# A fused attention and expert layer: early output bias, x in three parts, matmul fillers and a new stage order

## The edit

The bias row is no longer padded with zeros in a cleared tile and multiplied by ones. It is loaded into all 128 partitions from ScalarE's queue, second in it, and multiplied by a matrix of 1/128. The gate and up weights move to the queue of SyncE, behind x. x comes in three parts (batches 0 and 1, 2 and 3, 4 to 7) and not two. Fillers are matmuls of the identity and not transposes: eleven at the start, four before the first transpose, one before the first query, two before the second transpose of probabilities. The lists of all engines are put in a new order: the queries and scores of batches 0 to 2 stand together, six batches have their values added before the first gate product, and some waits of TensorE for other engines' counts are new or moved. The last batch's result has its own semaphore.

```diff
             sp.dma_start(x_all[:, 0:2 * BT, :], x_dram[:, 0:2 * BT, :]).then_inc(x_first_in, 16)
-            sp.dma_start(x_all[:, 2 * BT:TILES, :], x_dram[:, 2 * BT:TILES, :]).then_inc(x_rest_in, 16)
-            sp.wait_ge(vector_set, 1)
-            sp.dma_start(bo_pad[0:1, :], bo).then_inc(bo_in, 16)
+            sp.dma_start(x_all[:, 2 * BT:4 * BT, :], x_dram[:, 2 * BT:4 * BT, :]).then_inc(x_next_in, 16)
+            sp.dma_start(x_all[:, 4 * BT:TILES, :], x_dram[:, 4 * BT:TILES, :]).then_inc(x_rest_in, 16)
+            sp.dma_start(gate_up[:, :, :], gate_up_t.rearrange("d (a h) -> d a h", a=2)).then_inc(gate_up_in, 16)
             sp.dma_start(down_w[:, :, :], down_t.rearrange("(c p) d -> p c d", p=P)).then_inc(down_in, 16)
...
             act.dma_start(attn_sb[:, :], attn_w).then_inc(attn_in, 16)
-            act.dma_start(gate_up[:, :, :], gate_up_t.rearrange("d (a h) -> d a h", a=2)).then_inc(gate_up_in, 16)
+            act.dma_start(bo_wide[:, :], bo.broadcast_to([P, D])).then_inc(bo_in, 16)
             act.dma_start(router_w[:, :], router_t).then_inc(router_in, 16)
...
-                pe.wait_ge(ident_set, 2)
                 for _ in range(count):
-                    nc.tensor.transpose(banks[b][:, 0:P], ident[:, :], ident[:, :])
+                    nc.tensor.matmul(banks[b][:, 0:P], ident[:, :], ident[:, :], start=True, stop=True)
...
-                nc.tensor.matmul(banks[b][:, 0:D], ones[:, :], bo_pad[:, :], start=True, stop=False)
+                nc.tensor.matmul(banks[b][:, 0:D], mean_of[:, :], bo_wide[:, :], start=True, stop=False)
...
-            warm_up(14, 0)
-            m_product(1)
-            vo_product(2)
+            pe.wait_ge(ident_set, 2)
+            warm_up(7, 0)
+            warm_up(4, 1)
+            vo_product(1)
+            m_product(2)
             out_bias_product(3)
             q_bias_product(4)
+            warm_up(4, 5)
             pe.wait_ge(xn_by_vector, 1)
             turn_xn(0, 5)
+            warm_up(1, 6)
             query(0, 6)
-            value(0, 7)
             pe.wait_ge(xn_by_vector, 2)
-            turn_xn(1, 0)
-            scores(0, 2)
-            query(1, 1)
-            value(1, 4)
+            turn_xn(1, 7)
             pe.wait_ge(xn_by_vector, 3)
-            turn_xn(2, 5)
-            turn_probs(0, 3)
+            turn_xn(2, 0)
+            scores(0, 1)
+            query(1, 2)
+            query(2, 4)
+            value(0, 5)
             scores(1, 6)
-            query(2, 7)
-            attend(0, 0)
-            value(2, 2)
-            scores(2, 1)
-            turn_probs(1, 5)
-            attend(1, 4)
+            scores(2, 7)
+            value(1, 0)
+            value(2, 3)
+            turn_probs(0, 2)
+            warm_up(2, 4)
+            turn_probs(1, 4)
+            attend(0, 1)
...
+            attend(4, 3)
...
+            attend(5, 6)
+            logits(3, 7)
+            pe.wait_ge(xs_lo_ready, 1)
+            scores(6, 1)
+            turn_xs(1, 0)
...
+            gate_and_up(0, 0, 6)
...
+            down_last(7, 2, 1, 7)
+            down_rest(6, 6)
+            down_last(7, 3, 1, 7)
```

More of the change, by code:

```diff
@@ L216, in store @@
                 d = i - SORTED
-                sp.wait_ge(y_done, d + 1 if i < LAST else d + BT)
+                if i < LAST:
+                    sp.wait_ge(y_done, d + 1)
+                else:
+                    sp.wait_ge(last_y_done, BT)
                 sp.dma_start(out_dram[:, tiles_of(i), :], y_all[:, tiles_of(d), :]).then_inc(out_stored, 16)
@@ L440, in _ @@
[L440 to L443, removed]
+            keep_q(1, 2)
+            keep_q(2, 4)
+            exponents(0, 1)
+            keep_vo(0, 5)
+            keep_vo(1, 0)
+            exponents(1, 6)
+            keep_probs(0, 2)
+            exponents(2, 7)
+            keep_probs(1, 4)
+            keep_vo(2, 3)
+            keep_xn(3, 5)
+            keep_probs(2, 0)
+            normalise1(4)
+            normalise1(5)
@@ L454, in _ @@
-            tanh_of_gate(0, 2, 6)
+            keep_q(5, 7)
+            keep_xm(0, 0)
+            keep_xm(1, 4)
+            keep_xm(2, 5)
+            exponents(3, 2)
+            act.wait_ge(scored, 3)
+            keep_q(6, 3)
+            tanh_of_top(0)
+            keep_vo(5, 1)
+            exponents(4, 6)
+            keep_probs(3, 4)
+            keep_xn(7, 7)
+            exponents(5, 0)
+            tanh_of_top(1)
+            tanh_of_top(2)
+            keep_vo(6, 1)
+            weigh_xm(0)
@@ L455, in _ @@
+            keep_probs(4, 3)
+            keep_probs(5, 0)
+            keep_vo(7, 6)
+            round_xs(0, 1)
+            act.wait_ge(scored, 4)
+            keep_q(7, 7)
             keep_xm(3, 0)
[L456 to L459, removed]
+            weigh_xm(1)
             weigh_xm(2)
-            exponents(5, 0)
-            tanh_of_top(3)
-            round_xs(2, 7)
-            exponents(6, 2)
-            act.wait_ge(scored, 4)
@@ L483, in _ @@
-            tanh_of_gate(2, 2, 2)
-            tanh_of_gate(2, 3, 4)
-            keep_probs(7, 6)
+            keep_unrouted(0, 2)
+            keep_unrouted(1, 4)
+            round_xs(1, 0)
+            round_xs(2, 3)
+            keep_unrouted(2, 5)
+            tanh_of_gate(0, 0, 6)
+            tanh_of_top(3)
+            keep_xm(4, 4)
+            weigh_xm(3)
+            tanh_of_gate(0, 1, 5)
+            keep_xm(5, 0)
+            exponents(6, 1)
+            round_xs(3, 7)
+            tanh_of_gate(0, 2, 3)
@@ new lines, in _ @@
+            tanh_of_gate(0, 3, 0)
+            keep_unrouted(3, 4)
+            tanh_of_gate(1, 0, 1)
+            exponents(7, 2)
+            tanh_of_gate(1, 1, 7)
+            tanh_of_gate(1, 2, 4)
+            tanh_of_gate(1, 3, 6)
+            tanh_of_gate(2, 0, 5)
+            tanh_of_gate(2, 1, 2)
+            tanh_of_gate(2, 2, 3)
+            tanh_of_gate(2, 3, 0)
+            tanh_of_gate(3, 0, 1)
+            tanh_of_gate(3, 1, 6)
+            keep_probs(6, 5)
+            keep_probs(7, 2)
@@ L486, in _ @@
+            tanh_of_gate(3, 2, 1)
+            tanh_of_gate(3, 3, 2)
+            keep_xm(6, 1)
             tanh_of_top(4)
             tanh_of_top(5)
+            keep_xm(7, 7)
+            weigh_xm(4)
+            keep_unrouted(4, 1)
+            weigh_xm(5)
+            round_xs(4, 2)
+            keep_unrouted(5, 6)
+            round_xs(5, 7)
             tanh_of_top(6)
[L489 to L492, removed]
+            tanh_of_gate(4, 0, 1)
@@ new lines, in _ @@
+            tanh_of_gate(4, 2, 5)
+            round_xs(6, 6)
+            weigh_xm(7)
+            keep_unrouted(6, 2)
+            tanh_of_gate(4, 3, 7)
+            keep_unrouted(7, 4)
+            tanh_of_gate(5, 0, 0)
+            round_xs(7, 1)
+            tanh_of_gate(5, 1, 6)
+            tanh_of_gate(5, 2, 2)
+            tanh_of_gate(5, 3, 4)
+            tanh_of_gate(6, 0, 1)
+            tanh_of_gate(6, 1, 7)
+            tanh_of_gate(6, 2, 0)
+            tanh_of_gate(6, 3, 6)
+            tanh_of_gate(7, 0, 2)
@@ L542, in moments1 @@
             def moments1(i):
-                dve.wait_ge(x_first_in if i < 2 else x_rest_in, 16)
+                dve.wait_ge(x_first_in if i < 2 else x_next_in if i < 4 else x_rest_in, 16)
                 for t in range(BT):
@@ L730, in _ @@
-            row_maxima(2, 1)
             normalise1(3)
             mean_shift1()
-            later_constants()
             row_inverse(2)
-            add_attention(1, 4)
+            add_attention(0, 1)
+            moments2(0)
+            add_attention(1, 6)
+            moments2(1)
+            add_attention(2, 7)
             normalise2(0)
-            moments2(1)
-            row_maxima(3, 3)
+            moments2(2)
             normalise2(1)
+            normalise2(2)
+            row_maxima(3, 2)
@@ L740, in _ @@
+            row_maxima(4, 6)
             top_logit(0, 7)
-            add_attention(2, 4)
             rule_out_others(0, 7)
-            moments2(2)
+            row_inverse(3)
+            row_maxima(5, 0)
             weight_of_expert(0)
[L745 to L748, removed]
+            top_logit(1, 5)
+            rule_out_others(1, 5)
+            top_logit(2, 3)
+            row_inverse(4)
+            rule_out_others(2, 3)
@@ L749, in _ @@
+            add_attention(3, 6)
+            row_inverse(5)
+            moments2(3)
             weight_of_expert(1)
+            weight_of_expert(2)
+            normalise2(3)
             rest_of_xs(0, 1)
[L751 to L760, removed]
@@ L795, in _ @@
[L795 to L802, removed]
[L803 to L808 removed]
+            add_attention(4, 3)
+            moments2(4)
+            add_attention(5, 6)
@@ new lines, in _ @@
+            top_logit(3, 7)
+            moments2(5)
+            normalise2(4)
+            rest_of_xs(1, 0)
+            rest_of_xs(2, 3)
+            normalise2(5)
+            weight_of_expert(3)
+            rule_out_others(3, 7)
```

(251 more changed lines are left out.)

362 lines of the change are left out of this document (55 added, 307 removed).

## The computation

```python
x = x + attn(layernorm(x))            # q, k, v, softmax(q k / sqrt(128)) v, w_out, + b_out
h = layernorm(x).reshape(-1, 128)
logits = h @ gate_w.T
top_v, sel = max(logits), argmax(logits)
out = 0
for e in range(8):
    xs = h * (sigmoid(top_v) * (sel == e))[:, None]
    g, u = xs @ w_gate[e].T, xs @ w_up[e].T
    out = out + (u * silu(g)) @ w_down[e].T
x = x + out.reshape(8, 256, 128)
```

## Baseline

| what | before |
| --- | --- |
| median time of three runs (lowest to highest) | 98.2 us (97.75 to 98.32) |
| time of the profiled execution | 97.62 us |
| span of the profiled execution | 95.8 us |
| TensorE matmul busy | 87.0 us (91%) |
| VectorE busy | 67.0 us (70%) |
| ScalarE busy | 51.7 us (54%) |
| TensorE share of the chain that ended last | 84% |
| share of that chain waiting for the load of the output bias | 7% |

### Its profile

The page is one execution under the profiler, slowest core; times in us unless marked ns, Lnnn a source line. Parts: engine busy times, 40 slices in busy tenths (PEclk is TensorE's granted clock), DMA queues, the critical chain, the costliest instruction groups (busy, mean ns, idle before and its releaser), DMA issues.

```text
span 95.8 us, 2003 instructions
## 1 busy us (share of the span) xinstructions
PE 87.0 (91%) x664; PEld 81.3 (85%) x664; DVE 67.0 (70%) x269; ACT 51.7 (54%) x156; POOL 16.3 (17%) x34
## 2 busy tenths in 40 slices
PE   3953699996999999999999999999999999999980
PEld 3943587795899899999999999999999999999970
DVE  3190842989939939888658999379889589785650
ACT  1410253976999887897892445088754534532000
POOL 6142038019130303000003610000300000000000
PEclk9999555999999999999999999999999999999998
DMA  2998000000000000000100000011000010000033
GB/s 19 351 311 196 0 0 0 0 0 3 0 7 0 3 0 0 7 0 0 55 0 0 7 3 0 0 55 55 7 0 3 0 55 0 7 0 0 3 109 109
DMA packets 5228, 3.28 MB, mean 34 GB/s; under 512 B 353, under 2 KB 4962, under 8 KB 5218
## 3 DMA queue, kind: packets, MB, share of 16 engines
q1 hardware_dynamic: 4786, 2.36, 8.8%
q10 hardware_dynamic: 432, 0.79, 2.8%
HBM read 2.10 MB, written 1.05 MB: 33 GB/s over the span
## 4 chain that ended last, share of the span: by engine, by line
PE 84%; DMA 7%; DVE 2%; ACT 2%; issue 1%; DVEq 0%; ACTq 0%
PE bank L1009 15%; PE bank L941 8%; PE bank L998 8%; PE bank L999 8%; PE bank L1000 8%; PE bank L958 8%; DMA bo_pad<-in_bo 7%; PE bank L913 6%; PE bank L922 4%; PE bank L996 4%; PE bank L949 4%; PE bank L934 4%; PE bank L970 3%; PE bank L977 2%; ACT probs L340 1%
## 5 line engine op out<-in xcount | busy, mean ns | idle before, releaser
L392 ACT ACTIVATE tanh_g<-bank 128x256 f32<-128x256 f32 x32 | 12.3, 386 | 15.8 <-PE bank L1000 14.7
L998 PE MATMUL bank<-xs_hi,gate_up_lo 128*128 128x256 f32 x64 | 20.7, 323 | 0.0
L1000 PE MATMUL bank<-xs_hi,gate_up_hi 128*128 128x256 f32 x64 | 17.9, 280 | 0.0
L999 PE MATMUL bank<-xs_lo,gate_up_hi 128*128 128x256 f32 x64 | 17.9, 280 | 0.0
L1009 PE MATMUL bank<-down_w,hid_t 128*128 128x128 f32 x128 | 16.7, 277 | 0.0
L1009 PEld LDWEIGHTS bank<-down_w,hid_t 128*128 128x128 f32 x128 | 15.5, 192 | 0.1
L681 DVE SCALAR_TENSOR_TENSOR silu<-tanh_g,bank 128x256 f32<-128x256 f32 x32 | 12.6, 414 | 2.9 <-ACT tanh_g L392 2.6
L998 PEld LDWEIGHTS bank<-xs_hi,gate_up_lo 128*128 128x128 f32 x64 | 12.3, 192 | 0.3
L691 DVE SCALAR_TENSOR_TENSOR hid_t<-bank,silu 128x256 f32<-128x256 f32 x32 | 12.3, 418 | 0.1
L999 PEld LDWEIGHTS bank<-xs_lo,gate_up_hi 128*128 128x128 f32 x64 | 12.2, 190 | 0.0
L1000 PEld LDWEIGHTS bank<-xs_hi,gate_up_hi 128*128 128x128 f32 x64 | 12.0, 188 | 0.0
(11 more groups left out here) (100 smaller groups left out, 159.7 us busy)
## 6 DMA issues: line engine op xcount, KB each, us to landing
out_x<-y_all SPq DMA_DIRECT2D x8, 128.0 KB, 1.8
x_all<-in_x SPq DMA_DIRECT2D x1, 768.0 KB, 7.7
gate_up<-in_gate_up_t ACTq DMA_DIRECT2D x1, 512.0 KB, 5.0
attn_sb<-in_attn_w ACTq DMA_DIRECT2D x1, 257.5 KB, 3.4
x_all<-in_x SPq DMA_DIRECT2D x1, 256.0 KB, 4.1
down_w<-in_down_t SPq DMA_DIRECT2D x1, 256.0 KB, 6.1
router_w<-in_router_t ACTq DMA_DIRECT2D x1, 4.0 KB, 5.2
bo_pad<-in_bo SPq DMA_DIRECT2D x1, 0.5 KB
```

Source lines behind the costliest of these rows:

```text
L392: nc.scalar.activation(tanh_g[:, z % DEEP, :], banks[b][:, 0:SEQ], ACT.Tanh, scale=0.5).then_inc(tanh_done, 1)
L998: nc.tensor.matmul(half, w_lo, xs_hi[:, d, :], start=(which == 1), stop=False)
L999: nc.tensor.matmul(half, w_hi, xs_lo[:, d, :], start=False, stop=False)
L1000: last = nc.tensor.matmul(half, w_hi, xs_hi[:, d, :], start=False, stop=True)
```

## Timing with the edit

Faster: a run takes 5.0% less time than it did.

| | before | after |
| --- | --- | --- |
| median (lowest to highest), four runs each | 98.19 us (97.75 to 98.32) | 93.04 us (92.64 to 93.97) |
| time of the profiled execution | 97.62 us | 93.01 us |
| span of the profiled execution | 95.8 us | 91.2 us |
| TensorE matmul busy | 87.0 us (91%) | 86.1 us (94%) |
| chain that ended last: TensorE, DMA | 84%, 7% | 91%, none |

The change takes 5.0% off: the ratio is 0.9496, with a 95% interval of 0.942 to 0.9573.

The account below looks back on a forecast made before the run. TensorE was taken as the bound, busy almost without a break from about 24 to 92.6 us, with gains ahead of it: 3 + 2.8 + 1 - 0.5 - 2.5 = 3.8 us, so 98.2 becomes about 94.4 us, range 91.3 to 97.8.

Parts of the forecast that it names:

- The early bias, 3 us: Start of the chain: with the bias early, the first transpose of tokens starts near 7.4 us, not 10.4: about 3 us won.
- The clock, 2.8 us: Chain up to 17 us: about 5.6 us run at clock 0.50; a clock kept up, mostly by matmul fillers, gives 2.8 us.
- The order, charged with 2.5 us of new waits: Attention part: six batches pass before the first gate product, leaving less TensorE work to hide behind; 2.5 us of waits charged.
- The rival by which ScalarE and VectorE bound the attention phase: Attention phase: TensorE waits 6 us or more, its clock falls again, about 100 us; slower by over 1% had chance 0.09.
- the short waits for ScalarE: Before 24 us: TensorE's short waits for ScalarE, counted as 1 us to be won.
- The fillers behind the weight products: Fillers placed behind the weight products, charged as 0.5 us of added time.

## Review

### Why the prediction was right, and where it was not

**The main cause.** In the traces of the change TensorE's clock no longer falls to its half level (0.50, 1.2 GHz) in the first batches, and the new order is what turns that into time. From the first query to the attention product of the second batch the kernel before took 11.71 us and the changed one 9.80, with 0.66 us more work in it; the first query itself came 1.68 us earlier. In a repeat of the changed kernel on another chip (95.24 us, before there 98.51) the first query came at 11.75 us, hardly earlier than the 11.83 of before, and the span was still 3.0 us shorter: 1.92 us in the same stretch and 1.0 behind it. No part does this alone: on the chips of the experiments the loads and fillers in the old order gave a ratio of 0.9838, the order alone 0.9915, and all together 0.9604: 4.0% where the two add up to 2.5% (by the medians of all runs 3.3% and 2.5%). The intervals of the two, added, reach 3.6%, so the times by themselves hardly show more than a sum; the traces show the interplay. In the old order a full clock shortened that stretch only from 11.71 to 10.84 us, because TensorE then stood waiting for ScalarE and VectorE, busy for 3.2 of every 4 us. In the new order, with three batches under way, the same stretch takes 12.06 us at a clock of 0.50 up to about 18 us and 9.79 us at full clock.

**Time and direction.** Forecast were 94.4 us, from 91.3 to 97.8; measured were 93.04 us, and on another chip 95.24 us with 98.51 before. The place was right: the gain lies ahead of 24 us, and the part behind the second batch's attention moved by 1.01 us, of which 0.66 is work that had been done earlier.

**The early bias, 3 us.** The step said that the first transpose of tokens would start near 7.4 us. It started at 8.99 us and not at 10.44, so 1.45 us were won. The wait for the bias did go, but the normalised tokens were no longer made from 6.79 us on: eleven filler matmuls hold back the weight products, VectorE waits 0.86 us for one of them, and its list puts the moments of two further batches first and not of one. The tokens came at 8.37 us. The step took one side of a two-sided wait from the old trace and held it fixed, while the change moves it. The load is also not early in every run: with the same kernel the bias landed at 6.2 us in one trace and at 8.2 us in another, where VectorE also waited 0.60 us for the second part of x, and the span followed (91.2 and 92.8 us).

**The clock, 2.8 us.** The step said that 5.6 us of work at half clock would take half the time. The mechanism was right and its condition was missing: the gain supposes that TensorE's own work is the limit there. Of the 5.6 us about 4.4 (1.19 + 0.21 + 0.85 + 0.43 + 1.72 in the chain of before) lie behind the start of the first query, so 2.2 us should have come out of the stretch from there to the second batch's attention. In the old order, with the new loads and fillers, 0.87 us came out. In the new one 2.27 us came out (12.06 us with the loads and fillers of before, 9.79 with the new ones).

**What holds the clock.** The forecast gave it to the fillers. With none of them, in the new order and with the new loads, the traced query still takes 1.19 us, its time at half clock, and the kernel 96.73 us; which of them are needed, the eleven at the start or the seven later, was not tried. And they are not enough: with order and fillers kept and the loads of before put back, TensorE waited 2.76 us between fillers, the clock averaged 0.54 in the stretch from 8 to 12 us, and that execution took 97.97 us (the median of ten was 97.2, and five lay between 95.3 and 96.7). In a trace of the changed kernel with a wait of 1.70 us the matmuls kept full rate. Between these two traces the bias lands 0.82 us later, and the span is 3.4 us longer, with 3.16 us of them ahead of the first query: a later load can cost more than its own delay. That TensorE's clock goes down after a pause is what the Trainium skill says in "TensorE: Matmul & The Clock Gate", section "HAM oscillation"; its example has longer pauses than the 2.70 us after which it fell in the kernel before, and here the measurement decides.

**Matmuls, not transposes, as fillers.** With each matmul replaced by two transposes the kernel took 95.19 us, beside 95.24 for the change itself on another chip, with spreads of 4.6 and 1.7 us, so nothing of the gain is shown to come from the kind. The windows of the identity tile's instructions in that kernel (stretch, busy of TensorE, of its weight load and of GpSimd, clock, DMA share, GB/s) hold transposes alone, and until 5.3 us TensorE does nothing else:

```profile
3.50:4.00 0.50, 0.50 (x4) 0.50 (x4) 0.00 (x0) 1.00 1.08 338
4.00:4.50 0.50, 0.50 (x5) 0.50 (x4) 0.00 (x0) 1.00 0.89 245
4.50:5.00 0.50, 0.50 (x7) 0.50 (x6) 0.00 (x0) 1.00 0.47 106
```

From 4.5 us on they go faster, 7 to half a microsecond and not 4 or 5. The Trainium skill says in "TensorE: Matmul & The Clock Gate", "Part 4: PE-mode transpose", that the full clock does not engage for transposes; here the measurement differs, and it decides.

**The order, charged with 2.5 us of new waits.** This step failed in its sign. From 24 to 32 us TensorE is busy for 7.97 of 8 us with six batches in attention, as it was before (7.96), and after 8.7 us it waits 0.7 us in all. I had read ScalarE's 7.74 of 8 us as a limit about to bind; it went down to 7.44. The rival by which ScalarE and VectorE bound the attention phase, for about 100 us, did not come true either. At full clock, with the loads and the fillers in place on either side, the order takes 1.05 us off the stretch from the first query to the second batch's attention and 1.04 off the rest, 2.1 us of both; at half clock it is worth 0.5 us of both together, in the profiled executions (11.71 + 72.26 against 12.06 + 71.4). The two errors, 1.55 us too much for the bias and at least 2.5 us too little for the order, partly cancelled in the sum of 3.8 us; that it came near the measured time is in part luck.

**The small terms.** For the short waits for ScalarE 1 us was forecast; they went from 0.7 + 0.8 to 0.5 + 0.2 us, so 0.8 us. The fillers behind the weight products were charged 0.5 us. Where the bias came early, the four ahead of the first transpose ran while the tokens were not ready and cost nothing; where it came at 8.2 us they stood on the chain for 1.00 us. Two more stand in the middle stretch and take 0.45 us there, and the eleven at the start, which the forecast did not charge, cost the delay of the tokens told above.

**Left open.** Why the bias lands at 6.2 us in some executions and near 8.2 in others: each kernel has one profile, and on one chip alone it came at 6.1, 7.9 and 8.1 us. Which part of the new loads matters, as the bias, the parts of x and the gate and up weights were only moved together, and what the fillers do without the other parts: neither was tried. And which wait lets the clock fall: with the loads and fillers in the old order it fell near 10 us after a wait of only 1.1 us, in the trace of the changed kernel with 1.7 us it did not, and in two of the four executions of that repeat the mean clock was 0.982.

### What to carry to other kernels

A clock that falls costs what TensorE could have done in that time and not half of the time itself: before counting it, look whether the handovers to other engines would let a faster TensorE go on. Parts of a change that each look worth one per cent can be conditions of each other, here a short wait, work to bridge it, and batches enough to use the clock, so try them together before dropping one. When a wait is taken away, look up anew when the other operand will be ready, in the order that the change itself writes.

### What was not expected of the hardware

The granted clock of a trace is 1.00 from the start of the span even where the matmuls show half rate. In the kernel after, the first fillers go 4 or 5 to half a microsecond, and more only from 5 us on (windows of the fillers alone: stretch, busy of TensorE and of its weight load, clock, DMA share, GB/s):

```profile
4.50:5.00 0.50, 0.50 (x4) 0.50 (x4) 1.00 0.43 105
5.00:5.50 0.50, 0.50 (x6) 0.50 (x6) 1.00 0.62 171
```

In the changed kernel without fillers the same line said 1.00 up to 16 us, with 11 matmuls in 4 us. Such a line is to be read beside the durations.

The bias in all partitions, 64 KB and not 0.5, seems to take room from the other loads. Between 4.5 and 6.5 us the kernel before moved 335 GB/s, the changed one 220 and its repeat 163 (all engines, then clock, DMA share, GB/s; before, after, repeat):

```profile
4.50:6.50 2.00, 1.55 (x8) 1.25 (x6) 1.55 (x9) 0.28 (x1) 0.65 (x2) 1.00 1.09 335
```

```profile
4.50:6.50 2.00, 2.00 (x17) 2.00 (x17) 0.95 (x6) 0.26 (x1) 0.55 (x2) 1.00 0.79 220
```

```profile
4.50:6.50 2.00, 2.00 (x16) 2.00 (x15) 1.07 (x6) 0.17 (x1) 0.50 (x2) 1.00 0.59 163
```

With the order and fillers of the changed kernel and the loads of before, the rate was 372 GB/s, so it goes with the loads. That the broadcast itself causes it, and not the other loads that moved with it, was not tried.
